# First stage as a pipeline of eight parts, 16 slots a turn, with VectorE's lists in pieces and four sets of q operands

**Trace summary.** How to read it: one execution, slowest core, us unless ns; L and a number is a source line. 1 busy time by engine, 2 the same in 40 slices (tenths; PEclk the granted TensorE clock), 3 DMA queues, 4 the chain that set the end, 5 groups by cost and what they waited for, 6 DMA issues and landing times. The chain is left out here.

```text
span 4670.5 us, 79185 instructions
## 1 busy us (share of the span) xinstructions
PE 4004.9 (86%) x24162; PEld 1444.2 (31%) x24162; DVE 3626.6 (78%) x8224; ACT 3197.2 (68%) x5743; POOL 1827.9 (39%) x2585
## 2 busy tenths in 40 slices
PE   3545455599999999999999999999999999999954
PEld 2222222123333333333333333333333333333323
DVE  3666666588888888888888888888888888888729
ACT  1223222168888888888888888888888888888843
POOL 4333332223334444433434444334344444334338
PEclk7667666589999999999999999999999999999975
DMA  3112211222323222233222232323232223332112
GB/s 108 51 57 59 62 51 48 64 81 90 96 86 97 86 91 88 93 93 94 90 89 94 86 93 89 96 90 95 86 97 86 93 86 94 92 95 89 57 53 68
DMA packets 388026, 386.64 MB, mean 83 GB/s; under 512 B 104280, under 2 KB 341256, under 8 KB 385904
## 3 DMA queue, kind: packets, MB, share of 16 engines
q1 hardware_dynamic: 381472, 369.15, 25.4%
q0 software_dynamic: 6144, 12.60, 1.0%
HBM read 234.92 MB, written 146.53 MB: 82 GB/s over the span
## 5 line engine op out<-in xcount | busy, mean ns | idle before, releaser
L576 DVE TENSOR_REDUCE mx<-s_ps 128x1 f32<-128x512 f32 x4096 | 2614.3, 683 | 584.1 <-PE s_ps L313 573.8
L477 ACT ACTIVATE probs<-st_ps 128x512 f32<-128x512 f32 x4096 | 2243.0, 605 | 612.1 <-PE st_ps L301 601.2
L313 PE MATMUL s_ps<-k_ops,q_ops 48*128 48x512 bf16 x4096 | 1296.2, 387 | 18.2 <-DMA k_ops<-scr_k 3.0
L301 PE MATMUL st_ps<-q_ops,k_ops 51*128 51x512 bf16 x4096 | 1204.1, 383 | 21.8 <-ACT probs L477 20.6
L325 PE MATMUL o_ps<-probs,v_ops 128*32 128x512 f32 x8192 | 1093.5, 606 | 0.0
L301 PEld LDWEIGHTS st_ps<-q_ops,k_ops 51*128 51x128 bf16 x4096 | 273.0, 94 | 1153.5 <-ACT probs L477 993.8
L716 POOL CAST m_parts<-mxT 128x32 bf16<-128x32 f32 x128 | 26.8, 210 | 1034.4 <-DVE mxT L582 1034.4
L313 PEld LDWEIGHTS s_ps<-k_ops,q_ops 48*128 48x128 bf16 x4096 | 311.2, 93 | 373.5 <-DVE mx L576 308.0
L1147 ACT ACTIVATE t_probs<-t_st_ps 125x512 f32<-125x512 f32 x256 | 145.0, 595 | 282.2 <-PE t_st_ps L1067 281.0
L746 POOL TENSOR_SCALAR o_neg<-o_norm,ndw 128x512 f32<-128x512 f32 x64 | 99.7, 1558 | 576.7 <-DVE o_norm L593 576.7
L385 PE MATMUL work_ps<-hT,wt 128*128 128x512 f32 x512 | 290.0, 649 | 30.4 <-ACT hT L509 27.7
(11 more groups left out here) (194 smaller groups left out, 4446.9 us busy)
## 6 DMA issues: line engine op xcount, KB each, us to landing
scr_q<-parts SPq DMA_DIRECT2D x384, 128.0 KB, 1.9
scr_k<-parts SPq DMA_DIRECT2D x384, 128.0 KB, 1.9
q_ops<-scr_q SPq DMA_DIRECT2D x512, 96.0 KB, 2.2
k_ops<-scr_k SPq DMA_DIRECT2D x512, 96.0 KB, 2.3
wt<-in_w_tail SPq DMA_DIRECT2D x64, 708.0 KB, 4.5
xs<-x_hist SPq DMA_DIRECT2D x64, 256.0 KB, 2.8
xt<-x_hist SPq DMA_DIRECT2D x64, 256.0 KB, 2.7
x_hist<-x SPq DMA_DIRECT2D x64, 256.0 KB, 2.0
```

What stands on the lines that cost most here:

```text
L301: mm(st_ps[t % 3][:], k_ops[par][rows, g // 2, kt * P:(kt + 1) * P], q_ops[par][rows, g // 2, :], start=True, stop=True).then_inc(st_ready, 1)
L313: mm(s_ps[t % 3][:], q_ops[par][rows, g // 2, qt * P:(qt + 1) * P], k_ops[par][rows, g // 2, :], start=True, stop=True).then_inc(s_ready, 1)
L477: A(probs[:, s % 4, n % 4, :], st_ps[t % 3][:], ACT.Exp, scale=SCALE).then_inc(exp_done, 1)
L576: V.reduce_max(mx[:, f, c:c + 1], s_ps[t % 3][:], AX.X).then_inc(s_taken, 1)
```

**Old kernel.**

| | before |
|---|---|
| time, median of 3 (us) | 4674.28 (4659.43 to 4677.55) |
| profiled execution, its own time (us) | 4672.32 |
| its span (us) | 4670.5 |
| mean granted TensorE clock | 0.908 |
| busy in the span (us): PE, DVE, ACT, POOL | 4004.9, 3626.6, 3197.2, 1827.9 |
| busy in 400 to 500 us: PE, DVE, ACT, POOL | 52.7, 66.3, 27.7, 32.5 |

**Reference program.**

```python
h = tok(x)                                    # sum of three gathered rows per token, 128 wide
h = h + attn(layernorm(h), source, value)     # 8 heads of 16, 250 keys; out = softmax(q k / 4) v Wo + bo
x_bd = layernorm(h)
# attn:
q = (target @ Wq + bq).reshape(B, L, 8, 16)
scores = einsum('blhe,she->bhls', q, k)
out = einsum('bhls,she->blhe', softmax(scale * scores), v)
# gate (and, or, xor; two rows lo and hi; 160 hidden units each; one output column is used):
hid = relu(x_ge @ w1 + b1); y = hid @ w2 + b2
sel = where(is_and, y_and, where(is_or, y_or, y_xor))
res = clip(round(sel), 0, 15)
h = h + x_bd.at[80:112].add(2 * one_hot(res) * active)
```

**Patch.** The stage becomes a pipeline of 23 turns, unrolled, with seven turns between a sequence's gather and its last store. A turn has 16 slots; in each TensorE writes one transposed score tile (of sequence n-4) and one score tile (in slots 0 to 7 the second half of sequence n-3, in slots 8 to 15 the first half of n-2). The rest of the work is put in numbered slots between them. Besides: the gate's second layer is a matmul (`gate_out`) behind ScalarE's ReLU instead of products with accumulation on VectorE; the three normalisations go to ScalarE as scale and shift, which GpSimd computes; q's and the maxima's splits are all on GpSimd; the maxima are turned by VectorE in blocks of 32 by 32; all indices are loaded at once; PSUM has one bank for o, and `hid_ps` and `y_ps` of their own; `taps_in`, `h0`, `h1`, `h2`, `x_bd` are double, `t_q_ops` fourfold, `hb` sixfold.

```diff
-        q_ops = [sb(f"t_q_ops{i}", [P, HEADS, TOK], BF16) for i in range(2)]
+        q_ops = [sb(f"t_q_ops{i}", [P, HEADS, TOK], BF16) for i in range(RING)]
...
-        o_ps = [ctx.enter_context(nc.psum_tensor(f"t_o_ps{i}", [P, TOK], F32)) for i in range(2)]
-        work_a = ctx.enter_context(nc.psum_tensor("t_work_a", [P, TOK], F32))
-        work_b = ctx.enter_context(nc.psum_tensor("t_work_b", [P, TOK], F32))
+        o_ps = ctx.enter_context(nc.psum_tensor("t_o_ps", [P, TOK], F32))
+        work = ctx.enter_context(nc.psum_tensor("t_work", [P, TOK], F32))
+        hid_ps = ctx.enter_context(nc.psum_tensor("t_hid_ps", [P, TOK], F32))
+        y_ps = ctx.enter_context(nc.psum_tensor("t_y_ps", [P, TOK], F32))
...
+            for n in range(TURNS):
+                s1, s3, s7 = n - 1, n - 3, n - 7
+                if live(s7):
+                    sp.wait_ge(h2_done, s7 + 1)
                     sp.nop(nofuse=True)
+                    sp.dma_start(h_hist[s7], h2[s7 % 2][:].rearrange("p a b -> p (a b)")).then_inc(h_stored, 16)
+                if live(s3):
+                    stage_maxima(s3)
+                if live(s1):
+                    stage_q(s1)
...
+            def hidden(s, k):
+
+                i, c = k // 4, k % 4
+                if k == 0:
+                    pe.wait_ge(fT_done, s + 1)
+                    pe.wait_ge(gates_loaded, 16 * COMBOS)
+                pe.wait_ge(relu_done, 8 * s + k)
+                mm(hid_ps[0:CHUNK, :], gate_ops[:, i, c * CHUNK:(c + 1) * CHUNK], fT[:], start=True, stop=True).then_inc(hid_ready, 1)
...
+                for c in range(4):
+                    last = mm(y_ps[32 * c:32 * c + VW, :], w_out[:, c, i, :], hid[0:CHUNK, i, c, :], start=i == 0, stop=i == 1)
+                last.then_inc(gate_ready, 1)
...
+            def turn(n):
+                s1, s2, s3, s4, s5, s6 = n - 1, n - 2, n - 3, n - 4, n - 5, n - 6
+                for k in range(SLOTS):
+                    if live(s4):
+                        score_t(s4, k)
+                    if k < EARLY and live(s3):
+                        score(s3, EARLY + k)
+                    if k >= EARLY and live(s2):
+                        score(s2, k - EARLY)
+                    if k == 1 and live(s5):
+                        weigh(s5, 3)
+                    if k == 1 and live(s6):
+                        turn_features(s6)
+                    if k == 3 and live(s5):
+                        turn_quad(s5, 1)
+                    if 3 <= k < 11 and live(s6):
+                        hidden(s6, k - 3)
+                    if k in (5, 9, 13) and live(s4):
+                        weigh(s4, k // 4 - 1)
+                    if k == 5 and live(s5):
+                        turn_o(s5)
+                    if k == 6 and live(s1):
+                        turn_y(s1, s6)
+                    if k == 7 and live(s5):
+                        project_o(s5)
+                    if k == 8 and live(s1):
+                        project_q(s1)
+                    if k == 10 and live(s6):
+                        gate_out(s6, 0, s1)
+                    if k == 11 and live(s4):
+                        turn_quad(s4, 0)
+                    if k == 12 and live(s6):
+                        gate_out(s6, 1, s1)
+                    if k == 14 and live(s6):
+                        turn_gate(s6)
...
+            def scale_rows(dst, src, i):
+
+                for a in range(QT):
+                    last = A(dst[:, a, :], src[:, a, :], ACT.Identity, bias=shift[:, i, a:a + 1], scale=rstd[:, i, a:a + 1])
+                return last
...
+                    if k == 4 and live(s1):
+                        normalise_y(s1)
...
+                    if 3 <= k < 11 and live(s6):
+                        relu(s6, k - 3)
...
+                    if k == 9 and live(s1):
+                        keep_q(s1)
...
+                    if k == 12 and live(s5):
+                        normalise_gate(s5)
...
+                    if k == EARLY and live(s3):
+                        turn_maxima(s3)
+                    if k < EARLY and live(s3):
+                        maxima(s3, EARLY + k)
+                    if k >= EARLY and live(s2):
+                        maxima(s2, k - EARLY)
+                    if k == 0 and live(s1):
+                        convolve(s1)
+                    if k == 1 and live(s1):
+                        statistics(h0[s1 % 2], 0, s1)
+                    if k == 2 and live(s7):
+                        round_gate(s7)
+                    if k == 3 and live(s7):
+                        mark_gate(s7)
+                    if k == 4 and live(s5):
+                        normalise_quad(s5, 1)
+                    if k == 4 and live(s7):
+                        gated(s7)
+                    if k == 5 and live(s7):
+                        statistics(h2[s7 % 2], 2, s7)
+                    if k in (6, 7) and live(s6):
+                        choose(s6, k - 6)
+                    if k == 8 and live(s5):
+                        attended(s5)
+                    if k == 9 and live(s5):
+                        statistics(h1[s5 % 2], 1, s5)
+                    if k == 12 and live(s4):
+                        normalise_quad(s4, 0)
+                    if k >= 13 and live(s5):
+                        features(s5, k - 13)
+                    if k == 15 and live(s6):
+                        read_gate(s6)
...
+            for n in range(TURNS):
+                s0, s1, s3, s5, s7 = n, n - 1, n - 3, n - 5, n - 7
+                if live(s0):
+                    gather(s0, 0)
+                if live(s1):
+                    root(0, s1)
+                if live(s0):
+                    gather(s0, 1)
+                if live(s7):
+                    root(2, s7)
+                if live(s3):
+                    split_maxima(s3)
+                if live(s5):
+                    root(1, s5)
+                if live(s1):
+                    split_q(s1)
+                if live(s0):
+                    gather(s0, 2)
...
+                if live(s1):
+                    add_bias(s1)
```

**Effect.** New time over old: 0.941, so faster.

| | before | after |
|---|---|---|
| time, median (us) | 4671.85 (4659.43 to 4677.55, 4 runs) | 4391.97 (4390.42 to 4404.60, 4 runs) |
| ratio, 95% interval | | 0.941 [0.9384, 0.9436] |
| profiled execution, its own time (us) | 4672.32 | 4390.89 |
| its span (us) | 4670.5 | 4389.1 |
| first load of the next stage (us from the start) | 893.3 | 612.6 |

The account below looks back on a forecast made before the run. A chain of engine hand-overs was taken to bound the first stage; with it slack, the stage would end at 659 us instead of 893, saving 234: 4674 - 234 = 4440 us, range 4375 to 4535.

Parts of the forecast that it names:

- the chain that the prediction named: First stage, before: hand-overs among VectorE, ScalarE, GpSimd and TensorE after the last maximum, without scores running, bound the turn of 50.3 us.
- VectorE's lighter load: First stage: VectorE's 33 us a turn loses gate products (about 6), normalisations (5) and q_rest; 21.5 left, near 27 with gaps.
- The sum: First stage's end: first score at 65 us, then filling, full and draining turns and the last three: 659 us, before 893.
- 34 us for a full turn: Pipelined first stage: the fullest engine, TensorE near 29 us, plus in-order handshakes over 16 slots; ten such turns.
- the start: First stage's beginning: first score at 65 us as before, then five filling turns of 25 us, GpSimd bound.
- The drain: First stage's end: three draining turns of 28 us and 45 us for the last three.
- The other side: 22 turns instead of 18, each held at 42 us by GpSimd's fixed order: stage ends near 947, kernel 4728 us; slower 0.04.
- the fullest engine: Pipelined first stage: sets the turn once the chain is slack; TensorE near 29, GpSimd about 28, VectorE near 27, ScalarE about 22 us.

**Why the prediction was right in direction and a little slow in size.**

A turn is one pass of the stage, in which each sequence under way gets its next part; a score tile is one of the 16 blocks of scores that TensorE writes and VectorE takes the maximum of; the rest is all work of a turn but the score tiles, the exponentials and the weighted sum. The prediction said that only the first stage changes and that no engine is full there, so a chain of handshakes bounds the turn; that spreading a sequence over eight turns turns the chain into slack; and that the stage would end at 659 us instead of 893, for 4440 us. Measured: 4391.97 us, with the stage's end at 612.6 us.

- **The main cause: the work behind the scores no longer stops TensorE; parts of different sequences, and the score tiles, fill each other's waits.** Before, TensorE was busy 26.4 us of a turn of 51.4 and stood for 25.0, some 18 of them in two waits for VectorE's list. After, it was busy 27.5 us of 31.5 and stood for 4.0. So the chain that the prediction named was there, and it went. The order alone accounts for over half of the gain: with the same work, buffers and depth, but TensorE, ScalarE and VectorE doing the rest of a turn only after its score tiles, the kernel took 4545.1 us, and so 153 of the 280 us gained are the interleaving with the score tiles (turn 31.5 us instead of 39.4). Of these 7.9 us a turn, 4.4 are TensorE's waits, and 3.4 are the same matmuls at a granted clock of 0.83 instead of 0.74, which the prediction did not count as a gain of its own. With the rest listed sequence by sequence besides, the chain from the features to the last projection took 48 us instead of 25, the turn 74.0 us, and the kernel 4993 us, slower than the kernel before. That run had waits of 9 and 8 us a turn of its own making, so it shows the direction and not an exact share.
- **How much VectorE's lighter load gave stays partly open.** The sum took the gate products (6 us a turn) and the normalisations (5 us) off VectorE. That holds as work: VectorE's busy time fell from 34 us a turn (66.3 us in 100, turn of 51.4) to 23.5. In the new order this work is worth little: with the normalisations back on VectorE the kernel lost only 14.5 us. In the old one it stood in the chain: leaving out 16 of the 24 products a turn in the kernel before gained 43 us, 2.8 us a turn for 3.9 us of work, which makes about 68 us for all 24 if nothing took their place. If each of the 10.6 us taken off VectorE were worth as much, 16 turns would give about 120 us, an estimate and an upper one, for the work went into the lists of engines in the same chain. So the lighter load can't be excluded as a large part of the 127 us that remain without interleaving with the score tiles, beside the independence of the parts: no run had the kernel before with the work moved alone.
- **The first step that was off: 34 us for a full turn.** It measured 31.5 us. TensorE was put at 29 us busy, at the clock of before, and had 27.5 at a clock that rose from 0.68 to 0.83. The allowance for in-order handshakes on top of it was 5 us, and 4.0 were spent. ScalarE was put at 22 and had 21.8. VectorE, put near 27 with its gaps, was busy 23.5, and GpSimd, put at 28, had 21.1 us and twelve gaps of 0.3 us; neither sets the turn. Ten turns at 2.5 us less are 25 us.
- **The second: the start.** The sum kept 65 us for the first score and 25 us for each of five filling turns, so the first full turn would begin at 190 us. The first score came at 54.9 us and the sum of taps of turn 7 at 175.6 us: 14 us less. Ten of the 14 us lie ahead of the first score. The filling turns themselves were 23.8, 25.7, 27.2 and 29.9 us long; GpSimd's list, with twelve gathers of 0.95 us 0.30 us apart, fills the first of them, as forecast.
- **The drain** was put at 129 us and took about 123.
- **Two readings were slightly off.** A full turn of the kernel before was put at 50.3 us from the first and last gate product, which takes in the shorter turns at the start; the full ones took 51.4. The new stage has 23 turns and not 22. The forecast time hangs on neither.
- **The other side**, every turn held at 42 us by GpSimd's place in the order, had a true mechanism and a wrong size. The prediction gave this only as a way to end slower. The gathers behind the splits do hold VectorE at the head of a turn (2.28 us at 206.6 us), TensorE behind it (3.21 us), and the granted clock falls from 1.00 to 0.72. Without the gathers of sequences 2 to 15 a turn took 27.3 us, the clock was 0.95 and the kernel 64 us faster. So this costs 4 us a turn, not 8 or more. That run takes away GpSimd's load, VectorE's wait and the fall of the clock together.
- **What sets the new turn** was left as "the fullest engine". TensorE's list comes nearest: with the hidden units' matmuls done twice, TensorE was busy 1.8 us more a turn, the turn grew by 1.5 us and the kernel by 34, while 4.1 us more on VectorE gave 1.3 us a turn. The doubled matmuls also lengthen the hand-over to ScalarE's ReLUs, and no run parts the two.

**What to carry to other kernels.**

Where no engine is full, count the chain, not the work: in the finished pipeline, twelve operations a turn moved off VectorE were worth 15 us, while placing all work behind the scores between the score tiles gained 153 us. In the kernel before, work in the chain was worth more: 2.8 us a turn for 3.9 us of products. Depth alone is not enough, for each list here is worked through in order: with eight parts in flight and the lists ordered by sequence the kernel was 7% slower than without the pipeline. After such a change look at the turn's head: a late transfer that one in-order list waits for stops its neighbours too (2.28 us on VectorE, 3.21 us on TensorE here), and TensorE pays again in its clock.

**What the runs showed of the hardware.**

- A wait of 3.2 us on TensorE was followed by matmuls of 0.68 us that had taken 0.42; the granted clock of the next 8 us was 0.72.
- The same work on TensorE took busy time in inverse proportion to the granted clock: the 1242 or 1243 matmuls recorded in nine turns took 278 us at 0.74 (the rest behind the score tiles), 247 us at 0.83 (the kernel after) and 220 us at 0.94 (without gathers). The product is 206, 205 and 207 us.
- Four normalisations of 128 by 128 take 1.65 us on ScalarE in a row, 0.41 us each, though each is listed with 0.48 us: they overlap. On VectorE, put back there, the twelve of a turn added 4.1 us of busy time.
- On GpSimd a gather of 128 rows took 0.95 us and the next began 0.30 us later, also where nothing else was waited for. The power over 128 by 4 elements took 1.04 us, nearly as long as a subtraction over 128 by 512 (1.16 us).
